# A two-block transformer layer on eight cores: filler work of the attention steps re-ordered (keys, casts and squares, key norms, norm applies)

### What is the reference?

```python
x = L0_attn_a_z                       # 8 sequences x 2048 rows x 1024
x = x + attn_a(layernorm(x), ...)     # q, k, v through a 64-wide bottleneck, 16 heads of 64
x = x + ffn(layernorm(x), w1, b1, w2, b2)   # 1024 -> 4096 -> gelu -> 1024
x = x + attn_b(layernorm(x), w_qkv, w_proj, b_proj)   # full-width q, k, v, 16 heads of 64
x = x + ffn(layernorm(x), w1, b1, w2, b2)   # the same weights again
```

### Which lines change?

It changes only the order of the units in the list; no operation is added or taken out, and no size changes.

- In tile 0 the keys of pair 1 are made in steps 0 to 4; those of pair c from 2 on are made from step 8c-12 to step 8c-4 instead of 8c-6 to 8c-2, with norms a step or more behind their keys, and `fvo` moves two steps later.
- The cast and the square (`prep`) of an x block come one block after the residual add of that block, in the projection and in the down projection.
- The norms of the last three key blocks of a tile (`kbn` 5 to 7) go between the first four value blocks; in tile 1 to 3 the key blocks and norm applies are spread over steps 14 to 22, and what follows shifts by two steps.
- The query norms of the second attention run on across the tiles two blocks behind.
- In the attention of tile 5 (`fill_b`, u = 4, nothing carried over) the eight applies of the norm go to steps 14 to 20, one by one; before, `spread_groups` joined them into one group, all in step 13.

```diff
+def kb_rest(t):
+    for i in range(4):
+        yield "vb", t, i
+        if i < 3:
+            yield "kbn", t, i + 5
...
 def down_units(u, lo, hi):
     for i in range(lo, hi):
         yield "down", u, i // 8, i % 8
-        if u < NT and i % 8 == 7:
-            yield "prep", 3, u, i // 8
+        if u < NT and i % 8 == (0 if i < 63 else 7) and i > 7:
+            yield "prep", 3, u, i // 8 - (i < 63)
...
 def fill_first():
     s = [[] for _ in range(64)]
-    for c in range(1, 8):
-        spread(s, 8 * c - 6, 8 * c - 1, ka_units(c))
+    for i, un in enumerate(ka_units(1)):
+        s[i // 2].append(un)
+    places = (4, 5, 5, 6, 6, 7, 7, 9, 10, 12)
+    for c in range(2, 8):
+        for i, un in zip(places, ka_units(c)):
+            s[8 * c - 16 + i].append(un)
     for c in range(8):
         for h in range(2):
-            s[8 * c + h].append(("fvo", c, h))
+            s[8 * c + h + 2].append(("fvo", c, h))
...
         yield "proj", u, e
-        yield "prep", 2, u, e
+        if e:
+            yield "prep", 2, u, e - 1
...
# fill_a, u = 1 to 3
-        s[13].append(("stat", 2, u))
-        spread_groups(s, 14, 20, applies_with(u, kb_units(u - 1)))
-        s[20].extend(("up", u, i) for i in range(32))
-        spread(s, 21, 29, (("vb", u - 1, i) for i in range(8)))
+        s[13].extend((("prep", 2, u, 7), ("stat", 2, u)))
+        spread_groups(s, 14, 22, kb_units(u - 1))
+        spread(s, 15, 23, (("apply", 2, u, c) for c in range(8)))
+        s[22].extend(("up", u, i) for i in range(32))
+        spread_groups(s, 23, 27, kb_rest(u - 1))
+        spread(s, 27, 31, (("vb", u - 1, i) for i in range(4, 8)))
...
# between the two attentions: keys and values of tile 3
     for i in range(4):
         yield "vb", 3, i
-    yield from kb_units(3, 4, 8)
+        yield "kb", 3, i + 4
+        yield "kbn", 3, i + 1
...
# fill_b
-    spread_groups(s, 13, 20, applies_with(u, carry[10:]))
+    if carry:
+        spread_groups(s, 13, 20, applies_with(u, carry[10:]))
+    else:
+        spread(s, 14, 21, (("apply", 2, u, c) for c in range(8)))
```

More of the change, by code:

```diff
@@ L72, in kb_units, with qb_units, qb_norm @@
             yield "kbn", t, c - 3
[L73 to L79, removed]
+def kb_rest(t):
[3 more added lines that the diff above has]
+            yield "kbn", t, i + 5
+def qb_units(*tiles):
+    qs = [(t, c) for t in tiles for c in range(8)]
+    for i, (t, c) in enumerate(qs):
         yield "qb", t, c, 0
         yield "qb", t, c, 1
[L82 to L86, removed]
+        if i >= 2:
+            yield from qb_norm(*qs[i - 2])
+def qb_norm(t, c):
+    yield "qbn", t, c
+    if t and c == 7:
         yield "ebb", t
@@ L162, in fill_a @@
         s[4].append(("stat", 3, u - 1))
-        for e in range(8):
-            s[5 + e].extend((("apply", 3, u - 1, e), ("proj", u, e), ("prep", 2, u, e)))
-        s[13].append(("stat", 2, u))
-        spread_groups(s, 14, 20, applies_with(u, kb_units(u - 1)))
-        s[20].extend(("up", u, i) for i in range(32))
-        spread(s, 21, 29, (("vb", u - 1, i) for i in range(8)))
+        spread_groups(s, 5, 13, proj_units(u, u - 1))
+        s[13].extend((("prep", 2, u, 7), ("stat", 2, u)))
[4 more added lines that the diff above has]
+        spread(s, 27, 31, (("vb", u - 1, i) for i in range(4, 8)))
         if u == 1:
-            spread_groups(s, 29, 37, qb_units(0))
-        spread_groups(s, 37 if u == 1 else 29, 64, down_units(u, 0, DOWN_A))
+            spread_groups(s, 31, 39, qb_units(0))
+            s[39].extend(qb_norm(0, 6))
+            s[40].extend(qb_norm(0, 7))
+        spread_groups(s, 39 if u == 1 else 31, 64, down_units(u, 0, DOWN_A))
     else:
         spread_groups(s, 4, 12, proj_units(u))
-        s[12].append(("stat", 2, u))
+        s[12].extend((("prep", 2, u, 7), ("stat", 2, u)))
         spread(s, 13, 18, (("apply", 2, u, c) for c in range(8)))
@@ L185, in between @@
     yield from proj_units(3, 2)
+    yield "prep", 2, 3, 7
     yield from kb_units(2, 0, 4)
@@ L188, in between @@
     yield from applies_with(3, kb_units(2, 4, 8))
-    for i in range(4):
-        yield "vb", 2, i
+    yield from kb_rest(2)
     for i in range(32):
@@ L203, in between @@
         yield "vb", 3, i
-    yield from kb_units(3, 4, 8)
+        yield "kb", 3, i + 4
+        yield "kbn", 3, i + 1
+    yield "kbn", 3, 5
+    yield "vb", 3, 4
+    yield "kbn", 3, 6
+    yield "vb", 3, 5
+    yield "kbn", 3, 7
     yield "bstart",
@@ L211, in fill_b @@
     if u < 4:
-        spread(s, 0, 4, (("vb", 3, i) for i in range(4, 8)))
-        spread_groups(s, 4, 62, (un for t in (1, 2, 3) for un in qb_units(t)))
+        s[1].append(("vb", 3, 6))
+        s[3].append(("vb", 3, 7))
+        spread_groups(s, 4, 62, qb_units(1, 2, 3))
+        s[62].extend(qb_norm(3, 6))
+        s[63].extend(qb_norm(3, 7))
         return s
@@ L217, in fill_b @@
     spread_groups(s, 4, 12, proj_units(u))
+    s[12].append(("prep", 2, u, 7))
     spread(s, 12, 13, carry[8:10])
     s[13].append(("stat", 2, u))
-    spread_groups(s, 13, 20, applies_with(u, carry[10:]))
+    if carry:
+        spread_groups(s, 13, 20, applies_with(u, carry[10:]))
+    else:
+        spread(s, 14, 21, (("apply", 2, u, c) for c in range(8)))
     s[20].extend(("up", u, i) for i in range(32))
@@ L232, in tail @@
     yield from proj_units(u)
+    yield "prep", 2, u, 7
     yield from down_units(6, 48, 56)
```

### What does the profiler show before the change?

One profiled execution on the slowest core, in us unless ns is written; L12 is line 12 of the kernel. 1 busy time (PEld: TensorE's weight loads), 2 busy tenths in 40 slices (PEclk: granted clock), 3 DMA queues, 4 the chain that ended last, 5 costly groups with the idle time before them and its releaser, 6 DMA issues.

```text
span 2392.1 us, 33407 instructions; the slowest of 8 cores (2386.4 to 2392.1 us)
## 1 busy us (share of the span) xinstructions
PE 2160.0 (90%) x10192; PEld 842.7 (35%) x10192; DVE 965.9 (40%) x1438; ACT 1405.4 (59%) x1548; POOL 291.8 (12%) x449
## 2 busy tenths in 40 slices
PE   5767889998999989998898899879999999999999
PEld 2222233333333333333343333324333333333344
DVE  4466542448144482346303255531343134313501
ACT  4567756865366553773321577756875687568330
POOL 3122100121030010200201311100010010000000
PEclk8799999999999999999999999999999999999999
DMA  5444635962352333422645733224344433443244
GB/s 157 86 85 100 142 92 146 158 151 95 126 171 84 106 115 119 163 69 71 195 149 187 244 113 132 99 74 140 116 139 156 142 111 135 160 139 109 86 137 132
DMA packets 74693, 307.09 MB, mean 128 GB/s; under 512 B 12000, under 2 KB 12128, under 8 KB 71264
## 3 DMA queue, kind: packets, MB, share of 16 engines
q1 hardware_dynamic: 44928, 166.78, 21.3%
q0 software_dynamic: 28304, 132.93, 20.6%
q10 hardware_dynamic: 1296, 5.24, 0.6%
HBM read 296.26 MB, written 59.77 MB: 149 GB/s over the span
## 4 chain that ended last, share of the span: by engine, by line
PE 75%; DVE 8%; ACT 7%; issue 7%; DMA 1%; POOL 1%; DVEq 0%; ACTq 0%; POOLq 0%; SPq 0%
PE F L788 18%; PE F L804 17%; PE S L599 10%; PE PO L616 10%; PE PO L617 8%; ACT PB L820 6%; PE F L765 2%; PE F L739 2%; PE F L775 2%; DVE TMP L1062 2%; PE F L750 1%; POOL NSQ L1251 1%; PE F L707 1%; DMA XR<-xt 1%; PE F L662 1%
## 5 line engine op out<-in xcount | busy, mean ns | idle before, releaser
L820 ACT ACTIVATE PB<-S,EB 128x1024 bf16<-128x1024 f32 x512 | 538.1, 1112 | 173.3 <-PE S L601 142.1
L820 ACT ACTIVATE PB<-S,EBB 128x1024 bf16<-128x1024 f32 x512 | 538.6, 1110 | 120.7 <-PE S L601 117.5
L804 PE MATMUL F<-HID,WR 128*128 128x512 bf16 x2048 | 485.1, 379 | 4.3 <-DVE XR L937 2.3
L788 PE MATMUL F<-XN,WR 128*128 128x512 bf16 x2048 | 449.0, 381 | 11.0 <-DVE XN L1064 7.4
L616 PE MATMUL PO<-PB,VR 128*128 128x512 bf16 x1024 | 399.1, 390 | 21.5 <-DVE OC L969 16.3
L599 PE MATMUL S<-QT,KB 64*128 64x512 bf16 x1024 | 347.1, 385 | 72.4 <-ACT PB L820 70.8
L617 PE MATMUL PO<-PB,VR 128*128 128x512 bf16 x1024 | 393.8, 385 | 0.0
L601 PE MATMUL S<-QT,KB 64*128 64x512 bf16 x1024 | 352.3, 389 | 0.0
L930 ACT ACTIVATE HID<-F,bcols 128x512 bf16<-128x512 f32 x256 | 175.2, 687 | 255.2 <-PE F L788 255.1
L788 PEld LDWEIGHTS F<-XN,WR 128*128 128x128 bf16 x2048 | 200.8, 98 | 258.7 <-issue 22.1
L804 PEld LDWEIGHTS F<-HID,WR 128*128 128x128 bf16 x2048 | 200.0, 98 | 247.1 <-issue 7.3
(11 more groups left out here) (138 smaller groups left out, 1531.5 us busy)
## 6 DMA issues: line engine op xcount, KB each, us to landing
WR<-w_b SPq DMA_DIRECT2D x256, 512.0 KB, 3.5
WR<-wqkv_b SPq DMA_DIRECT2D x48, 512.0 KB, 4.1
VR<-vb_h POOLq DMA_DIRECT2D x32, 768.0 KB, 6.0
w_b<-w POOLq DMA_DIRECT2D x32, 512.0 KB, 5.9
KB<-kb_h POOLq DMA_DIRECT2D x32, 512.0 KB, 4.9
KB<-ka_h POOLq DMA_DIRECT2D x24, 512.0 KB, 5.7
xs_h<-XR POOLq DMA_DIRECT2D x4, 2048.0 KB, 8.3
XR<-xs_h POOLq DMA_DIRECT2D x4, 2048.0 KB, 10.0
```

Source lines behind the costliest of these rows:

```text
L788: t = pe.matmul(ps[:, :], w[:, o:o + 128], chunk(XN, dc), start=(dc == 0), stop=(dc == 7))
L804: t = pe.matmul(ps[:, :], w[:, o:o + 128], chunk(HID, uc), start=(uc == 0), stop=(uc == 31))
L820: act.activation(PB[:, (s % 4) * 1024:(s % 4) * 1024 + 1024], SB[s % 2][:, :], AF.Exp, bias=(EB if u < 4 else EBB)[:, col:col + 1], scale= ...
```

### How long did it take before?

| | |
|---|---|
| median of 3 runs | 2394.52 us (2393.25 to 2394.58) |
| the profiled execution | 2393.19 us; span of its slowest core 2392.1 us |
| spans of the eight cores | 2386.4 to 2392.1 us |
| busy over the span | PE 2160.0 us (90%), ACT 1405.4 (59%), DVE 965.9 (40%), POOL 291.8 (12%) |
| chain that ended last | PE 75%, DVE 8%, ACT 7%, issue 7% |
| 80 to 240 us (in tile 0), summed from eight stretches of 20 us | PE busy 116.6 us of 160, ACT 116.7 |
| 1850 to 2100 us (in the second attention) | PE busy 242.4 us of 250, ACT 170.3 |

### What was expected?

The prediction took TensorE, busy 90% of the span, to bound the kernel, with gain only from its waits: 17 + 8 + 9 + 3 = 37 us, from 2394.5 to about 2357 us, range 2340 to 2378.

### What happened to the run time?

The edit saved 2.7% of the run time.

The kernel after takes 2330.18 us (median of 4 runs, 2328.62 to 2330.94) against 2394.31 us before; the ratio is 0.9732 (95% interval 0.972 to 0.9745).

A forecast was written before the change was run, and what follows sets the result against it.

The forecast's parts named there:

- The casts and squares, 3 us forecast: Projection: perhaps 3 of 4.9 us of waits for residual adds go, casts and squares no longer preceding the next add.
- ScalarE's own pace: Tile 0: steps fall back on ScalarE's exponentials, four in 4.13 us, so TensorE's 13.8 us of waits stay or grow.
- Tile 0, 17 us forecast: Tile 0, pair ends: TensorE's waits for GpSimd's squares nearly vanish for pairs 2 to 7, 17 of 21.7 us.
- Key and query norms, 9 us forecast: Key and query norms: waits of 10.5 us for casts and 9.5 us for maxima shrink by about 9 us.
- Tile 5's applies, 8 us forecast: Tile 5: with applies one to a step, about 8 of TensorE's 9.8 us wait for the copy of PO go.
- Little of it should come back later: Later stages: little of the gain is given back, since the stages behind are bound by TensorE.
- The strongest case for a slower kernel: Tile 0's waits become ScalarE or PO waits, VectorE holds later tiles: 2403 us; slower had a chance of 0.03.

### Why was the prediction right on the side and wrong on the size?

The main cause of the 64.1 us is order inside in-order engines: units that waited for another engine stood ahead of attention work that was ready, and in the end TensorE stood idle. On a core with all its records TensorE was idle 51.0 us less (233.3 before, 182.3 after); the other 13.3 us of that core's 64.3 are the same matmuls, which took less time at a higher granted clock (0.981 of full on average, 0.974 before). The prediction had no term for the clock. Four pieces, each alone in the kernel before, took 24 us (tile 0's keys), 24 us (casts and squares), 13 us (query norms and tile 5's applies) and 3.6 us (keys and values of the second attention). They add up to 64.6 us against 64.1 measured. Stage by stage they do not: from the start of tile 3 to that of tile 5 the pieces alone give 20.1 us and the whole change 14.8, and elsewhere the change gave more than the pieces. The pieces overlap there, and that the totals agree is in part luck.

- **The casts and squares, 3 us forecast: the largest miss.** The prediction sized this piece by the projection's waits for residual adds, 4.9 us on TensorE, and said that casts and squares would no longer stand in front of the next add. The step that failed is this choice of wait: what stood behind the square in ScalarE's queue was put at nothing. The wait that it did count hardly moved (4.2 us after). Alone the piece gave 24 us, 20 of them from the square, which runs on ScalarE: there it waited for the residual add with the exponentials queued behind it. With the squares alone one block later, ScalarE's waits for the adds fell from 182.3 to 110.3 us and TensorE's waits for exponentials from 70.8 to 55.0; with the casts alone one block later they were 178.7 and 68.2 us, and only about 3 us were gained. TensorE's busy time stayed (2160.0 before, 2158.0 with the whole piece alone), so this is not the clock. Most of the price stood in TensorE's waits for exponentials (70.8 us, 136 times), a row that the prediction left out of its sum and mentioned for tile 0 alone, as ScalarE's own pace.

- **Tile 0, 17 us forecast.** The place and the sign were right; alone the new order gave 24 us. The sum took 17 of 21.7 us of TensorE's waits for GpSimd's squares and nothing else. These waits did nearly vanish behind the first pairs, as was said, but in the first pairs they stayed: in the whole tile they fell by 13.7 us, from 24.0 to 10.3. The rest of the gain was put at nothing: waits of the fillers for the key maxima that free a bank (6.0 to 1.4 us) and for the copies of the keys (2.4 to none), and 3.0 us of TensorE's busy time, with the granted clock at 0.96 of full in the tile instead of 0.93. So 17 was too much for the wait that it named and too little for the tile. The new order moves the keys ahead and its norms apart, and neither is enough. With keys a whole pair earlier but norms as close behind them as before, ScalarE's waits for the bias fell from 30.7 to 6.6 us, those for score blocks rose from 19.4 to 43.5, and the kernel took 2397.4 us, no gain. With the norms a step apart but the keys still one pair ahead, the bias stayed late (21.4 us) and about 10 us came.

- **Key and query norms, 9 us forecast.** The two kinds were one term. The query norms, run on across the tiles (with tile 5's applies in the same run), brought 9.5 us in tile 4, more than the 5.4 us of TensorE's waits that went there: TensorE's idle time in the tile fell by 4.8 us and its busy time by 4.8, at a granted clock of 0.97 of full instead of 0.95. The keys and values alone brought 3.0 to 3.6 us, and not by the wait that was counted: 9.5 us of waits for maxima went, and 9.4 us of waits for applies, residual adds and casts of keys came in their place. What they gained lies from tile 3 to tile 4, where TensorE's busy time fell by 4.5 us, at a granted clock of 0.98 instead of 0.97, and its idle time did not fall.

- **Tile 5's applies, 8 us forecast.** TensorE's wait of 9.8 us for the copy of PO did go, but tile 5 became only 3.5 us shorter in the run with this change and the query norms alone: the up projection then stood 3.6 us before the last applies, which are now made just ahead of it, and TensorE's busy time in the tile rose by 3.2 us, while it worked in stretches at half clock that before fell in part into that wait.

- **"Little of it should come back later" was right.** With tile 0's order alone, its 24 us are still 23.2 us at the end of that run. In the whole change some waits grew (the up projection's for applies from 7.4 to 14.0 us), without taking the gain back. The strongest case for a slower kernel, that waits turn into waits for ScalarE and PO, appeared once: with the keys earlier and the norms as close as before, the gain of one wait was lost to another in full. The change moves the norms apart as well and avoids it.

### What carries over to other kernels?

When engines take their work in order, look at what stands behind a waiting instruction, not at its own wait: a square that waits 0.84 us for a residual add holds up its engine's whole queue for that time. Put a unit that needs another engine's result at least one unit of work behind it. Size such a move by all idle time of the bounding engine in that stage (here TensorE's 48.6 us in tile 0, of which 21.0 went), not by the row of the one wait that the change names; that is a ceiling and not a forecast. Look at the granted clock of the stage too, since TensorE's stands here were followed by stretches at half clock: a norm sum took 0.58 us instead of 0.38 after one of them. A longer lead without distance between producer and consumer changed only the name of the wait.

### What was not expected of the hardware?

ScalarE was busy 59% of the span before, and its idle time still cost the kernel: 20 us came from moving 96 squares of 0.63 us, at unchanged total work. The list of waits names only the last link of such a chain. In the kernel before, TensorE's wait for ScalarE's exponentials looks like a busy ScalarE, and only ScalarE's own timeline shows that it stood idle before a square just ahead. Part of the gain was not waiting at all: 13.3 of 64.3 us on one core were TensorE's own matmuls, with the same count, at a granted clock of 0.981 of full instead of 0.974.
